# Two-layer block with a 16-expert layer: expert rows by scatter instead of gather, and w2 fetched from its f32 original

**Profiler page.** How to read it: one execution, slowest core, us unless ns; L and a number is a source line. 1 busy time by engine, 2 the same in 40 slices (tenths; PEclk the granted TensorE clock), 3 DMA queues, 4 the chain that set the end, 5 groups by cost and what they waited for, 6 DMA issues and landing times.

```text
span 1934.3 us, 28776 instructions; the slowest of 8 cores (1896.4 to 1934.3 us)
## 1 busy us (share of the span) xinstructions
PE 1813.0 (94%) x9351; PEld 865.8 (45%) x9533; DVE 898.1 (46%) x1637; ACT 413.5 (21%) x638; POOL 523.7 (27%) x646
## 2 busy tenths in 40 slices
PE   5989999999999999999999989987899999999758
PEld 2534444444444444444444434433455555555323
DVE  5375555555523455555522685532344444444112
ACT  4542222222111222222200421100122222222000
POOL 1124121111100011111100220054555554553363
PEclk9999999999999999999999999999999999999979
DMA  9882588787777578888597999699676686673776
GB/s 233 165 224 112 116 132 127 117 130 114 127 175 166 108 120 123 121 122 124 81 199 160 154 133 134 74 313 315 226 216 207 176 302 194 158 253 107 251 217 215
DMA packets 121854, 325.87 MB, mean 168 GB/s; under 512 B 37808, under 2 KB 38192, under 8 KB 116464
## 3 DMA queue, kind: packets, MB, share of 16 engines
q0 software_dynamic: 76960, 216.45, 58.3%
q1 hardware_dynamic: 42448, 103.38, 15.7%
q10 hardware_dynamic: 2304, 4.20, 0.7%
HBM read 567.00 MB, written 112.98 MB: 352 GB/s over the span
## 4 chain that ended last, share of the span: by engine, by line
PE 81%; DMA 5%; DVE 4%; another core or an unknown queue 4%; issue 3%; ACT 1%; SPq 0%; POOL 0%; DVEq 0%; ACTq 0%; POOLq 0%
PE ps L1459 74%; DMA based<-xz 3%; PE ps L1463 3%; PE ps L1889 2%; DMA xt<-x 1%; PE ps L1913 1%; DVE ht L1189 1%; DMA xz<-x1d 0%; PE ps L1737 0%; DMA w13s<-w13d,widx 0%; DVE bt L1453 0%; PE ps L1472 0%; DVE hs L970 0%; DVE lnst L865 0%
## 5 line engine op out<-in xcount | busy, mean ns | idle before, releaser
L1459 PE MATMUL ps<-xta,strm 128*128 128x512 bf16 x2007 | 480.0, 379 | 3.2 <-DVE xt L993 1.1
L1459 PEld LDWEIGHTS ps<-xta,strm 128*128 128x128 bf16 x2048 | 200.2, 98 | 242.3 <-issue 1.5
L1459 PE MATMUL ps<-w13s,xgt 128*128 128x512 bf16 x1237 | 297.0, 383 | 7.1 <-DMA w13s<-w13d,widx 4.3
L1111 DVE TENSOR_TENSOR qt<-ps,wbc 128x512 bf16<-128x512 f32 x256 | 177.1, 692 | 195.3 <-PE ps L1463 148.2
L765 ACT ACTIVATE sil<-ps 128x512 bf16<-128x512 f32 x256 | 152.9, 597 | 450.0 <-PE ps L1463 249.1
L1459 PE MATMUL ps<-wds,act 128*128 128x512 bf16 x998 | 225.0, 379 | 1.4
L494 POOL DMA_DIRECT2D strm<-strm x128 | 68.1, 539 | 528.1 <-PE ps L1459 509.4
L1459 PEld LDWEIGHTS ps<-w13s,xgt 128*128 128x128 bf16 x1264 | 117.7, 98 | 121.2 <-issue 10.5
L1459 PE MATMUL ps<-w2s,aet 128*128 128x512 bf16 x606 | 147.9, 379 | 3.7 <-DVE aet L1444 1.6
L1459 PEld LDWEIGHTS ps<-wds,act 128*128 128x128 bf16 x1024 | 98.9, 98 | 115.2
L1116 DVE TENSOR_TENSOR mt<-qt,sil 128x512 bf16<-128x512 bf16 x256 | 109.0, 426 | 63.7 <-DVE qt L1111 33.6
(11 more groups left out here) (243 smaller groups left out, 1959.0 us busy)
## 6 DMA issues: line engine op xcount, KB each, us to landing
strm<-strm POOLq DMA_DIRECT2D x128, 304.0 KB, 6.4
w13d<-w POOLq DMA_DIRECT2D x64, 512.0 KB, 9.7
yd<-ye SPq DMA_DIRECT2D x79, 256.0 KB
w2d<-w POOLq DMA_DIRECT2D x32, 512.0 KB, 65.7
xt<-x SPq DMA_DIRECT2D x22, 512.0 KB, 19.4
xf<-xad SPq DMA_DIRECT2D x16, 512.0 KB, 5.5
wds<-wd POOLq DMA_DIRECT2D x32, 256.0 KB, 8.1
x1d<-xf SPq DMA_DIRECT2D x16, 512.0 KB, 4.7
```

Source lines behind the costliest of these rows:

```text
L1111: dv.up(e.tensor_tensor(qt[s][:, :], PS[2 + b][:, :], wbc[s][:, t], OP.mult), f"q{s + 1}", u, g)
L1459: return e.matmul(dst, lhsT, rhs, start=start, stop=stop)
```

**Old kernel.**

| | us |
|---|---|
| time, median of 3 (1940.91 to 1958.61) | 1945.06 |
| profiled execution | 1935.93 |
| its span, slowest core | 1934.3 |
| spans of the cores | 1896.4 to 1934.3 |
| TensorE busy | 1813.0 (94%) |
| VectorE busy | 898.1 (46%) |
| GpSimd busy | 523.7 (27%) |
| ScalarE busy | 413.5 (21%) |

**Task.**

```python
# per core: x [2048, 1024] f32; two layers
xn = layernorm(x)
x = x + ssm(xn) + ffn_low_rank(xn)        # layer 0
xn = layernorm(x)
xb = xn @ b_w.T + b_b                     # layer 1: linear scan over the tokens
h = scan(lam * h + (1 - lam) * xb)
attn = h @ c_w.T + c_b
scores = softmax(xn @ gate_w.T)           # 16 experts; best 2 of 4 groups, then the top 4
y = sum over the 4 chosen e of w[e] * ((silu(xn @ w1[e]) * (xn @ w3[e])) @ w2[e])
z = (silu(xn @ ws1) * (xn @ ws3)) @ ws2   # shared expert
x = x + attn + y + z
```

**Modification.** The expert inputs are written once in sorted order: each block of 128 tokens is read plainly and scattered four times to `xsd`, the empty places of the last blocks get rows of zeros, and the expert loop reads its blocks with plain DMAs of SyncE. The expert results are scattered by GpSimd to `yd`, which is now laid out as four planes in token order, and the end reads it with one plain DMA per block of tokens, issued by ScalarE. The bf16 copy `w2d` of w2 is not made any more: w2 is gathered from the f32 input, cast on the way. The order of the lanes is a list that begins with lanes 0 and 1 only, and their first weights are fetched during the products with ws2. The addition of c_b moves from GpSimd to VectorE, six of the sixteen base blocks stay on chip, the end goes through the token blocks in another order, and the first shared product is taken up by VectorE ahead of its last two scans. Buffers are moved to suit.

```diff
...
+SEQ = [0, 1, 0, 1] + [0, 1, 2, 3] * 18 + [2, 3, 2]
+BLK = [ln * LROWS + SEQ[:n].count(ln) for n, ln in enumerate(SEQ)]
+LAST = {n: max((m for m in range(n) if SEQ[m] == SEQ[n]), default=None) for n in range(NB)}
+LAST_OF = [max(n for n in range(NB) if SEQ[n] == ln) for ln in range(4)]
+XSLOT = [0, 1, 2, 3, 4, 5, 6, 7, 0, 1, 2, 3, 6, 7, 1, 0]
+KEPT = (1, 3, 5, 7, 9, 11)
+ORDER = KEPT + (0, 2, 4, 6, 8, 10, 12, 13, 14, 15)
+NEXT = {m: n for n, m in LAST.items() if m is not None}
...
-    w2d = dram("w2d", [2048, 4096], BF16)
-    yd = dram("yd", [NB * 128, D], BF16)
+    yd = dram("yd", [4 * T, D], BF16)
+    xsd = dram("xsd", [LANES * LROWS * 128, D], BF16)
...
-        lane_at = (0, 128, 32, 96)
+        lane_at = (0, 128, 152, 96)
...
+                def kx_load(blk):
+                    i = blk % 3
+                    if blk >= 3:
+                        e.wait_ge(kxs[i].s, kxs[i].at(blk - 3, 3))
+                    kxl[i].up(e.dma_start(out=kx[i][:, :], in_=xn1d[blk * 128:(blk + 1) * 128, :]), blk)
...
+                e.wait_ge(pe.s, pe.at("sh3", 31))
+                xz_load(4)
+                xz_load(5)
+                e.wait_ge(dv.s, dv.at("tables"))
+                xz_load(6)
+                xz_load(7)
+                free = {1: (None, 9), 2: (0, 8), 3: (None, 11), 4: (2, 10), 7: (None, 13), 8: (6, 12), 9: (None, 14), 10: (8, 15)}
                 for blk in range(16):
                     e.wait_ge(dv.s, dv.at("base", blk, 1))
-                    bss[blk % 8].up(e.dma_start(out=based[blk * 128:(blk + 1) * 128, :], in_=xz[blk % 8][:, :]), blk)
-                    if 1 <= blk and blk + 7 < 16:
-                        xz_load(blk + 7)
-
-                def bt_load(blk):
-                    btl[blk].up(e.dma_start(out=bt[blk][:, :], in_=based[blk * 128:(blk + 1) * 128, :]), blk)
-
-                for i in range(8):
-                    e.wait_ge(bss[i].s, bss[i].at(8 + i))
-                for n in range(NB):
-                    b = n % LANES * LROWS + n // LANES
-                    e.wait_ge(ac.s, ac.at("ye", n))
-                    e.wait_ge(dv.s, dv.at("ye", n))
-                    yds[n % 3].up(e.dma_start(out=yd[b * 128:(b + 1) * 128, :], in_=ye[n % 3][:, :]), n)
-                    if n in (40, 44, 48, 52, 56):
-                        bt_load((n - 40) // 4)
-                    if NB - 4 <= n < NB - 1:
-                        for blk in range(4 * (n - NB) + 21, min(4 * (n - NB) + 25, 16)):
-                            bt_load(blk)
-                for blk in range(16):
-                    e.wait_ge(dv.s, dv.at("out", blk, 1))
+                    if blk not in KEPT:
+                        i = XSLOT[blk]
+                        bss[i].up(e.dma_start(out=based[blk * 128:(blk + 1) * 128, :], in_=xz[i][:, :]), blk)
+                    if blk in free:
+                        old, new = free[blk]
+                        if old is not None:
+                            e.wait_ge(*stored(old))
+                        xz_load(new)
+                    if blk == 11:
+                        e.wait_ge(xps.s, xps.at(14))
+                        for i in range(3):
+                            e.wait_ge(kxs[i].s, kxs[i].at(13 + (i + 2) % 3, 3))
+                        rows_in(0)
+                        rows_in(1)
+                    if blk == 13:
+                        e.wait_ge(*stored(4))
+                        rows_in(2)
+                        rows_in(3)
+                for n in range(4, NB):
+                    e.wait_ge(pe.s, pe.at("xgt", n - 4))
+                    rows_in(n)
+                for ln in range(2):
+                    e.wait_ge(ac.s, ac.at("ye", LAST_OF[ln]))
+                    e.wait_ge(dv.s, dv.at("ye", LAST_OF[ln]))
+                    for blk in ((0, 2, 4, 6, 8, 10), (12, 13))[ln]:
+                        bt_load(blk)
+                e.wait_ge(pe.s, pe.at("y", NB - 1))
+                bt_load(14)
+                bt_load(15)
+                for i, blk in enumerate(ORDER):
+                    e.wait_ge(dv.s, dv.at("out", i, 1))
                     ots.up(e.dma_start(out=out[blk * 128:(blk + 1) * 128, :], in_=bt[blk][:, :]), blk)
...
-                pieces += [(w2d, "w2", r, c) for r in range(16) for c in range(2)]
...
                 def index(n):
-                    b = n % LANES * LROWS + n // LANES
+                    b = BLK[n]
                     return bass.IndirectOffsetOnAxis(ap=widx[:, b:b + 1], axis=0)
 
                 def weights13(n):
 
-                    ln = n % LANES
-                    if n >= LANES:
-                        e.wait_ge(pe.s, pe.at("h3", n - LANES))
+                    ln = SEQ[n]
+                    if LAST[n] is not None:
+                        e.wait_ge(pe.s, pe.at("h3", LAST[n]))
                     w13l[ln].up(e.indirect_dma_start(out=w13s[ln][:, :], out_offset=None, in_=w13d[:, :],
                                                      in_offset=index(n), bounds_check=last_row, oob_is_err=False), n)
 
                 def weights2(n):
-                    ln = n % LANES
-                    if n >= LANES:
-                        e.wait_ge(pe.s, pe.at("y", n - LANES))
-                    w2l[ln].up(e.indirect_dma_start(out=w2s[ln][:, :], out_offset=None, in_=w2d[:, :],
+                    ln = SEQ[n]
+                    if LAST[n] is not None:
+                        e.wait_ge(pe.s, pe.at("y", LAST[n]))
+                    w2l[ln].up(e.indirect_dma_start(out=w2s[ln][:, :], out_offset=None, in_=dI["w2"][:, :],
                                                     in_offset=index(n), bounds_check=last_row, oob_is_err=False), n)
 
-                def rows_in(n):
-                    b = n % LANES * LROWS + n // LANES
-                    if n >= 8:
-                        e.wait_ge(pe.s, pe.at("xgt", n - 8))
-                    xgl[n % 8].up(e.indirect_dma_start(
-                        out=xg[n % 8][:, :], out_offset=None, in_=xn1d[:, :],
-                        in_offset=bass.IndirectOffsetOnAxis(ap=inv[:, b:b + 1], axis=0)), n)
-
-                e.wait_ge(cbl.s, cbl.at(0))
+                def rows_out(n):
+
+                    b = BLK[n]
+                    e.wait_ge(ac.s, ac.at("ye", n))
+                    e.wait_ge(dv.s, dv.at("ye", n))
+                    yds[n % 4].up(e.indirect_dma_start(
+                        out=yd[:, :], out_offset=bass.IndirectOffsetOnAxis(ap=sidx[:, b:b + 1], axis=0),
+                        in_=ye[n % 4][:, :], in_offset=None, bounds_check=last_slot, oob_is_err=False), n)
+
+                def sort_rows(j):
+                    if j >= 64:
+                        xps.up(e.indirect_dma_start(
+                            out=xsd[:, :], out_offset=bass.IndirectOffsetOnAxis(ap=padx[:, j - 64:j - 63], axis=0),
+                            in_=zrow[:, :], in_offset=None), j - 64)
+                        return
+                    blk, k = j // 4, j % 4
+                    if k == 0:
+                        e.wait_ge(kxl[blk % 3].s, kxl[blk % 3].at(blk))
+                    kxs[blk % 3].up(e.indirect_dma_start(
+                        out=xsd[:, :], out_offset=bass.IndirectOffsetOnAxis(ap=gidx[:, j:j + 1], axis=0),
+                        in_=kx[blk % 3][:, :], in_offset=None), blk, k)
+
+                po.up(e.memset(zrow[:, :], 0.0), "zrow")
+                e.wait_ge(dv.s, dv.at("pads"))
+                e.wait_ge(po.s, po.at("zrow"))
+                done = 0
+                for m in range(2, 32):
+                    e.wait_ge(pe.s, pe.at("sh1", m))
+                    for _ in range(2):
+                        sort_rows(done)
+                        done += 1
+                e.wait_ge(pe.s, pe.at("sh3", 31))
+                e.wait_ge(dv.s, dv.at("widx"))
+                e.wait_ge(cxl.s, cxl.at(len(pieces) - 1))
+                weights13(0)
                 for blk in range(16):
-                    e.wait_ge(xzl[blk % 8].s, xzl[blk % 8].at(blk))
-                    po.up(e.tensor_tensor(xz[blk % 8][:, :], xz[blk % 8][:, :], cbt[:, :], OP.add), "cb", blk)
-                    if blk == 7:
-                        e.wait_ge(dv.s, dv.at("tables"))
-                        for i in range(2):
-                            e.wait_ge(xns[i].s, xns[i].at(14 + i))
-                        e.wait_ge(cxl.s, cxl.at(len(pieces) - 1))
-                        e.wait_ge(dv.s, dv.at("ash", 31))
-                    if 7 <= blk <= 8:
-                        weights13(blk - 7)
-                        weights2(blk - 7)
-                    if 9 <= blk <= 15:
-                        rows_in(blk - 9)
-                rows_in(7)
-                e.wait_ge(pe.s, pe.at("zsh", 15, 1))
-                weights13(2)
-                weights13(3)
-                weights2(2)
-                for i in range(4):
-                    e.wait_ge(bss[i].s, bss[i].at(8 + i))
-                weights2(3)
-                for i in range(4, 8):
```

(217 more changed lines are left out.)

58 lines of the change are left out of this document (30 added, 28 removed), and 2 rows, old and new, of the table _SHAPES.

**After the run.** Run time stayed within half a per cent, down by 0.49%.

The changed kernel takes 1934.55 us, the kernel before 1944.61 us in the same series (medians of 22 runs each); the ratio is 0.9951, with a 95% interval of 0.9927 to 0.9974. It is half a per cent faster, where 2.6% was forecast.

A forecast was written before the change was run, and what follows sets the result against it. TensorE was taken to bound the kernel, busy for 94% of the span. The terms summed as 1945 - 20 - 28 - 5 + 5 = 1897 us; the prediction was 1895 us, range 1872 to 1930.

The forecast's parts named there:

- The end: Last 94 us and the stretch before: 16 plain reads replace 64 row gathers, winning 28 of 42 us idle, clock included.
- The hand-over: From shared products to experts: earlier first weights, rows sorted earlier, six base blocks on chip, w2's cast gone; 20 us gain.
- The f32 reads of w2: Expert weight fetches: 2 MB read for 1 MB, some 75 us of transfers, mostly hidden under products; 5 us charged, scatters included.
- The rival named in the forecast: Lane changes: cast gathers at 122 GB/s stall TensorE some 15 us per cluster; about 1965 us; slower by over 1%: 0.06.
- The shared stage: VectorE hands out the first product before its last two scans, returning most of a 6.1 us wait: 5 us gain.

**Why the prediction was wrong.**

The forecast was 1895 us; 1934.55 us were measured. Its terms one by one, beginning with the end of the kernel:

- **The end.** The forecast gave 28 us to the plain reads in place of the 64 gathers. The end won more: from the first product with c_w to the end of the span it took 130 us on cores 0 to 3 and 102 us on cores 4 to 7, and takes 90 and 91 us now. Every variant of the changed kernel has a median of 90 to 91 us there, and the kernel before with only w2 read from f32 keeps 130 and 101: the gain belongs to the new end. It lies near the length of the products themselves; core 3 shows 86.8 us of them in its last 94 us. But the forecast reasoned from the bytes to be moved, and on cores 0 to 3 most of the gain is something else: TensorE had waited 22 to 34 us there for additions of VectorE, which was itself held up by something that the profile doesn't name. On cores 4 to 7, which had no such wait, the new end won 11 us. That the forecast's 28 us came near is in part luck.
- **The hand-over, the step that failed.** The forecast was that fewer stores, earlier first fetches and a relieved queue would win 20 us. It lost 16: the expert loop starts at 1334 us, not 1318 (21 us later on cores 0 to 3). With the scatters of the inputs left out it started at 1313 us; with half the bytes in w2's fetches at 1323 us. The scatters, the fetches of lanes 0 and 1, the residual reads and the base stores meet in the same 80 us. On cores 3 and 4 TensorE waited 17 to 18 us for residual blocks: on core 3 a base store took 22.4 us to land, and the next residual block, read only into the buffer that it frees, another 15.5 us. The other six cores waited 14.5 to 21.7 us for the sorted rows of the first blocks. The full queue of the kernel before was no loss: TensorE was busy for 108.5 of the 110 us from 1140 to 1250 us. Emptying it had nothing to give.
- **The f32 reads of w2, the term that was mis-sized.** 5 us were charged. Put alone into the kernel before they cost 1.72%, 33 us (interval 1.43% to 2.02%), and stretched its loop from 476 to 496 us. In the changed kernel, w2 fetched with half the bytes took the time from about 1934 to 1918 us, a difference whose intervals still touch. The rival named in the forecast, slow cast fetches that stall the lanes, had the right mechanism, though on seven of the eight cores of the changed kernel most of the stall stands in the first blocks and not at every change of experts: after 1400 us they wait 0 to 8 us for weights (17 us on core 5; 0 to 4 us in the kernel before), ahead of that 6 to 23 us.
- **The order of the fetches, not foreseen.** A fetch that brings nothing still waits its turn: block 2's was issued only after GpSimd had waited 12.9 us for two stored base blocks, landed 16.1 us after its issue, behind the first fetches of lanes 2 and 3, and TensorE waited 21.3 us for it on core 3. Lane 3's fetches, with that wait for the stores, moved behind it took the loop from 496 to 486 us; with half the bytes as well it was 474 us (on another chip). The Trainium skill, "DMA: Bandwidth & Descriptors", section "Two DMAs through the same engine are not ordered", says that within one queue of one DMA engine descriptors start in order; the 16.1 us fit that.
- **The shared stage.** 5 us were forecast from the earlier take-up of the first product. Without the scatters the stage takes 120 to 122 us in place of 123 to 124, so it gives 2 to 4 us. On cores 0 to 3 the rest of the change turned this into a loss: 129 to 131 us, with 6.8 us on the slowest core in which TensorE waited for nothing shown.

The main cause of the small gain, on the cores that set the time (0 to 3): the end won 39 us, and the stretch up to the first blocks of the expert loop gave 38 us back, 21 before the loop and 17 in it. There w2's doubled reads, the scatters of the inputs and the first fetches of four lanes stand together in a few tens of microseconds on the same DMA engines. With w2's bytes halved the kernel gained some 16 us, with the scatters left out some 12, with lane 3's first fetches later 4 to 8. These shares overlap and don't add up to the loss exactly, and each of the three intervals touches that of the changed kernel; the lengths of the stages, from one profiled execution of each variant, move the same way.

The bf16 copy can't simply be put back: with it the kernel took 1983 to 2009 us. The cast fills GpSimd's queue, the sorting scatters come late behind it, and SyncE's residual reads, which follow the scatters' own reads in its program, are issued some 55 us later. The Trainium skill, same page, section "SWDGE vs HWDGE vs iDMA", states that a cast during a DMA is issued from GpSimd only, so it can't be moved to another engine's queue; no run here tried that. No run put the residual reads ahead either.

What isn't settled: what VectorE waited for at the end of the kernel before, on cores 0 to 3 alone. The change took that wait away, but no run isolated it. On another chip the kernel before was slower on cores 4 to 7 instead (1928 to 1943 us, against 1901 to 1903 us), so the slower cores don't always have the same numbers; no trace shows whether the wait stands there. And what TensorE waits for in the shared stage, in the stretches named "issue".

**What to carry to other kernels.**

Work that is moved off the end lands somewhere: count the bytes of every queue in the stretch that receives it, the first blocks of a loop above all, and not the mean DMA share of the loop. A full queue is worth emptying only if something the bounding engine needs stands in it; and a fetch that is skipped at run time still has to be issued ahead of the large ones that nobody waits for yet. The same holds for an engine that issues plain reads in program order: what the bounding engine needs next shouldn't stand behind reads that wait for something slow. And look at every core before a wait of one core is called the cause.

**What was unexpected of the hardware.**

- The same 16.78 MB of expert rows cost the DMA engines nearly the same as 64 row gathers (45.7% of 130 us, 59.4 us) and as 16 plain reads (63.1% of 91 us, 57.4 us), both on core 3. So the end isn't shorter because each transfer costs less.

```profile
q0 software_dynamic: 5120, 16.78, 45.7%
```
```profile
q10 hardware_dynamic: 8448, 16.78, 63.1%
```

- While GpSimd issued the first 12 scatters in a row, TensorE stood still on cores 0 to 3 without a wait that the profile names: 1.9 to 6.8 us in all, and none on any core with the scatters left out. But on cores 4 to 7 of the same execution GpSimd issued as many or more in a row and TensorE had no such gap. From 1160 to 1180 us, core 3 and then core 6 (length, busy, granted clock, DMA share, GB/s):

```profile
1160.00:1180.00 20.00, 13.22 (x48) 0.74 0.79 267
```
```profile
1160.00:1180.00 20.00, 20.00 (x98) 1.00 0.78 276
```

  So neither the run of scatters nor the busy DMA engines make the gap by themselves. On the other chip it stands on cores 4, 5 and 6 (3.1, 4.0 and 0.8 us). What differs between the groups of cores is open.
- Put into the kernel before, the f32 fetches raised the DMA share from 1400 to 1500 us from 0.70 to 0.82, while the delivered rate was 219 GB/s for 227. The profile counts the bytes that such a fetch writes: the software queue of the changed kernel moved 196.54 MB, and the same 196.54 MB with w2 fetched as bf16. So a cast fetch occupies the engines longer for what it delivers.
